# Issuing the weighted values of two key tiles together in a transformer kernel on one core

**Profiler page.** How to read it: one execution, slowest core, us unless ns; L and a number is a source line. 1 busy time by engine, 2 the same in 40 slices (tenths; PEclk the granted TensorE clock), 3 DMA queues, 4 the chain that set the end, 5 groups by cost and what they waited for, 6 DMA issues and landing times. The chain is left out here.

```text
span 3757.6 us, 85257 instructions
## 1 busy us (share of the span) xinstructions
PE 3436.4 (91%) x30724; PEld 2122.8 (56%) x30724; DVE 2622.0 (70%) x7096; ACT 2329.4 (62%) x3699; POOL 1683.0 (45%) x3093
## 2 busy tenths in 40 slices
PE   0499999999999999999999999999999998699999
PEld 0255555555555555555555555555555554477776
DVE  6477777777777777777777777777777774477776
ACT  0167777777777777777777777777777776233333
POOL 3255555555555555555555555555555553000110
PEclk5699999999999999999999999999999999799999
DMA  5444444444444443444444444444444431211110
GB/s 153 104 88 91 90 91 91 91 91 88 88 93 88 90 91 89 91 90 89 92 90 90 90 91 90 90 90 91 90 91 91 90 85 35 64 28 32 31 33 21
DMA packets 181345, 309.28 MB, mean 82 GB/s; under 512 B 32904, under 2 KB 130576, under 8 KB 168096
## 3 DMA queue, kind: packets, MB, share of 16 engines
q1 hardware_dynamic: 180960, 304.23, 36.2%
HBM read 224.39 MB, written 75.55 MB: 80 GB/s over the span
## 5 line engine op out<-in xcount | busy, mean ns | idle before, releaser
L532 DVE TENSOR_REDUCE nmax<-work 128x1 f32<-128x384 f32 (+3 forms) x2816 | 1704.4, 637 | 696.1 <-PE work L344 678.9
L419 ACT ACTIVATE probsT<-scoresT 128x1024 f32<-128x1024 f32 (+3 forms) x2048 | 1373.8, 707 | 702.1 <-PE scoresT L309 695.7
L344 PE MATMUL work<-k_stack,q_stack 128*128 128x128 bf16 (+3 forms) x7168 | 1018.2, 246 | 88.8 <-ACT hT L458 47.1
L309 PE MATMUL scoresT<-q_stack,k_stack 111*128 111x128 bf16 (+3 forms) x7168 | 905.6, 243 | 50.6 <-ACT probsT L419 40.4
L344 PEld LDWEIGHTS work<-k_stack,q_stack 128*128 128x128 bf16 (+1 forms) x7168 | 500.2, 98 | 728.3 <-DVE nmax L532 294.5
L626 POOL TENSOR_TENSOR words<-words 1x1 f32<-1x1 f32 x1024 | 188.5, 184 | 1424.7 <-ACT probsT L419 1416.1
L325 PE MATMUL pv<-probsT,v_padded 128*32 128x512 f32 (+3 forms) x8192 | 763.5, 445 | 0.3 <-POOL probsT L628 0.2
L309 PEld LDWEIGHTS scoresT<-q_stack,k_stack 111*128 111x128 bf16 (+1 forms) x7168 | 553.3, 98 | 262.5 <-ACT probsT L419 112.7
L628 POOL TENSOR_SCALAR_AFFINE_SELECT probsT<-probsT 128x512 f32<-128x512 f32 x1024 | 642.4, 627 | 0.0
L386 PE MATMUL work<-w_of,hT 128*128 128x128 f32 x2048 | 284.6, 282 | 20.4 <-ACT hT L458 20.0
L958 PEld LDWEIGHTS expert_ps<-w_e,hidden 128*128 128x128 f32 x2048 | 242.7, 192 | 71.0 <-ACT hidden L1038 32.4
(11 more groups left out here) (127 smaller groups left out, 3346.7 us busy)
## 6 DMA issues: line engine op xcount, KB each, us to landing
parts_dram<-parts SPq DMA_DIRECT2D x128, 384.0 KB, 3.1
w_of<-wof_dram SPq DMA_DIRECT2D x64, 707.0 KB, 9.0
q_stack<-parts_dram SPq DMA_DIRECT2D x128, 192.0 KB
k_stack<-parts_dram SPq DMA_DIRECT2D x128, 192.0 KB
x_ln<-residual_stream SPq DMA_DIRECT2D x64, 256.0 KB, 7.5
q_stack<-parts_dram SPq DMA_DIRECT2D x128, 128.0 KB
k_stack<-parts_dram SPq DMA_DIRECT2D x128, 128.0 KB
x_res<-residual_stream SPq DMA_DIRECT2D x64, 256.0 KB, 7.4
```

What stands on the lines that cost most here:

```text
L309: last = nc.tensor.matmul(ST[v][:, a, q0 - j * P:q1 - j * P], KS[p][0:rows, h, j * P:(j + 1) * P], QS[p][0:rows, h, q0:q1], start=True, st ...
L344: last = nc.tensor.matmul(out[:, m * width + k0:m * width + k1], QS[p][0:rows, h, i * P:(i + 1) * P], KS[p][0:rows, h, k0:k1], start=True, ...
L419: nc.scalar.activation(PT[:, j, 2 * v:2 * v + 2, 0:width], ST[v][:, :, 0:width], ACT.Exp).then_inc(exp_done, 1)
L532: nc.vector.tensor_reduce(nmax[:, h:h + len(heads), i], src[:, 0:len(heads) * (i + 1) * P].rearrange("p (h c) -> p h c", h=len(heads)), AX ...
```

**Old kernel.**

| | before |
|---|---|
| time, median of 3 runs | 3764.72 us (3763.54 to 3765.86) |
| profiled execution, time | 3759.32 us |
| profiled execution, span | 3757.6 us |
| PE busy | 3436.4 us (91%) |
| DVE busy | 2622.0 us (70%) |
| ACT busy | 2329.4 us (62%) |
| POOL busy | 1683.0 us (45%) |
| 375 us of the steady part (1505 to 1880): PE, DVE, ACT busy | 360.54, 270.51, 267.30 us |
| granted clock in that stretch | 1.00 |
| matmul records of the weighted values, 8192 | 763.5 us busy |

**Task.**

```python
def mha(x, mask, Wi, bi, Wo, bo):          # 16 heads of 8, T = 512
    q, k, v = jnp.split(x @ Wi.T + bi, 3, axis=-1)   # then split in heads
    scores = jnp.einsum('bhqd,bhkd->bhqk', q, k) / math.sqrt(HD)
    scores = scores + mask[None]            # causal, with alibi slopes
    attn = jax.nn.softmax(scores, axis=-1)
    out = jnp.einsum('bhqk,bhkd->bhqd', attn, v)
    return out.transpose(0, 2, 1, 3).reshape(B, T, D) @ Wo.T + bo
for i in range(L):                          # L = 4
    xn = layer_norm(x, ln1_w[i], ln1_b[i])
    x = x + mha(xn, mask, in_proj_w[i], in_proj_b[i], out_proj_w[i], out_proj_b[i])
    xn = layer_norm(x, ln2_w[i], ln2_b[i])
    h = jax.nn.gelu(xn @ ffn1_w[i].T + ffn1_b[i], approximate=False)
    x = x + (h @ ffn2_w[i].T + ffn2_b[i])
```

**Modification.** Before, slot s issued the group of slot s - 2 in its third piece. After, even slots issue none, and odd slots issue the groups of slots s - 3 and s - 2, one right behind the other. In slot 1 these are groups 14 and 15 of the step before. The pairs are thus 512 and 384 columns in slots 3, 7, 11 and 15, and 256 and 128 columns in slots 1, 5, 9 and 13. Nothing else is changed.

```diff
                     for piece, count in enumerate(pieces(s)):
                         if piece < 2 and active(k, u, 0):
                             scores_for_exp(k, u, s, piece)
-                        off, back = (0, s - 2) if s >= 2 else (-1, s + 14)
-                        if piece == 2 and active(k, u, off):
+                        off, back = (0, s - 3) if s >= 3 else (-1, s + 13)
+                        if piece == 2 and s % 2 and active(k, u, off):
                             weighted_values(k, u, off, back)
+                            weighted_values(k, u, off, back + 1)
                         for _ in range(count):
                             if active(k, u, WORK[w][1]):
                                 work(k, u, w)
```

**After the run.** Run time went up by 2.1%.

The changed kernel takes 3842.23 us (median of 4 runs, 3841.42 to 3843.07), the kernel before 3765.04 us beside it: slower by 77 us, ratio 1.0206 with an interval of 1.0188 to 1.0223. The profiled execution of the changed kernel spans 3841.4 us.

What follows compares the result with a forecast made beforehand. The prediction took TensorE to bound the kernel where the change acts. From 3765 us it took off 85 us for joined groups and added 58 us for new waits, giving 3738 us, range 3675 to 3810 us.

Steps and rivals of the forecast that it cites:

- 58 us lost: Steady part: waits from emptied even slots, estimated at 0.9 us in a step, 64 times, about 58 us.
- TensorE bounds the kernel where the change acts, and the others mostly wait for it.: Steady part: TensorE's idle stretches are few and short; time moves by what TensorE saves less what it newly waits.
- Joining two groups saves 0.12 to 0.20 us, 85 us in all.: Odd slots: each joined second group saves 0.12 to 0.20 us; 8 joins, 64 steps, 60 to 100 us, taken as 85.
- The saved entry of 0.08 us: Score matmul ahead of a group: 0.31 us against 0.23 us ahead of other bf16 work, so entering costs 0.08 us.
- The emptied even slot costs 0.5 us ahead of slot 11.: Slot 11: TensorE comes up to 1.00 us earlier, ScalarE is not done; estimated loss 0.5 us in a step.
- All other slots of a step cost 0.4 us together.: Slots other than the slot 11 place: new TensorE waits estimated at 0.4 us together in a step.
- The early time is partly given back by later waits that shrink.: Odd slot: the lost early time comes back as work, in part covered by later waits that shrink; no separate size.
- The way to the other side: Four long bursts: pauses of 0.3 to 0.5 us in most, 1.5 us lost, 0.64 saved; about 3820 us; slower 0.33.

**Why the prediction was wrong.**

The forecast was 3738 us, a gain of 27 us from 85 us saved and 58 us lost. The kernel took 3842 us: 72 us saved and 148 us lost by the rows of a step, with 64 steps.

- **TensorE bounds the kernel where the change acts, and the others mostly wait for it.** Right for most of the step and wrong for a part of it. From the exponentials of slot 8 to those of slot 11 it took 9.14 us before and 9.15 us after, though the weighted values that TensorE issues ahead of slot 11's scores fell from 1.93 to 0.79 us. ScalarE, and GpSimd at the end, set this stretch before the change as well. From slot 12 to slot 13 it was 8.21 us both times, with a group of 256 columns gone from it. Time taken off TensorE there brought nothing, and a group moved out of there had to be covered elsewhere.
- **Joining two groups saves 0.12 to 0.20 us, 85 us in all.** About right. The 512 and 384 column groups took 1.00 and 0.78 us apart and 1.64 us together, the smaller pair 0.14 us less than apart as well, so 1.12 us in a step of eight pairs and 72 us in all on TensorE. Where TensorE doesn't set the time, the kernel got nothing of it. The saved entry of 0.08 us can't be told apart from the waits around it. When the first group was moved forward one piece in the odd slot and no longer joined, the kernel lost 106 us, a bound on the joining and not a measure of it, as the place changed too. The Trainium skill, TensorEngine Tiling (Array Packing), Key Properties, says that changing the tiling mode drains TensorE. The trace agrees with that: a score matmul took 0.31 us to the next start ahead of a group in column tiles and 0.23 us ahead of other work.
- **The emptied even slot costs 0.5 us ahead of slot 11.** Undersized. TensorE came early and waited 1.18 us for ScalarE where it had waited 0.35 us, so 0.83 us more. With ScalarE's four activations in slot 10 made one, that wait fell by 0.82 us, and the kernel got 29 us back, while the same edit gave the kernel before nothing that could be measured: ScalarE then waited 1.99 us in place of 1.16 us for GpSimd.
- **All other slots of a step cost 0.4 us together.** This is the step that failed. They cost 2.31 - 0.83 = 1.48 us, nearly four times as much. New waits of 0.60, 0.35 and 0.20 us for VectorE stand in slots 12, 0 and 2, and another 0.92 us, net of the entries saved, is spread over waits too short to be noted. The estimate looked at the one place with a visible wait and gave no reason for the 0.4 us of the rest. Seen from ScalarE's exponentials, the step grew by 0.39 us from slot 11 to slot 12, where the pair of slot 11 stands, and by 0.81 us from slot 13 to the next slot 8, in spite of six joins there.
- **The early time is partly given back by later waits that shrink.** Too hopeful. Some waits did shrink (for hT from 0.76 to 0.56 us), but the noted waits rose from 1.80 to 3.19 us in a step. The groups of weighted values have no noted idle time before them (0.0 us on the page of the changed kernel), which made them the filler that covered ScalarE and VectorE; the change put the even slot's filler behind the next slot's scores.
- **The way to the other side** was put as 0.3 to 0.5 us of pause at each long burst with joining worth 0.08 us, 3820 us. The direction was this one. The joining was in fact worth more than that, and the pauses much more.

The main cause is the order: the even slot's group of weighted values went behind the next slot's scores, which wait for ScalarE to release their tile, and behind plain scores that wait for VectorE. With two unjoined groups in each odd slot the kernel took 3818.87 us when the first stood ahead of these scores and 3948.32 us when it stood behind them, 129 us for that alone. The move has two sides, and no run parts them. TensorE is early at the odd slot's scores and waits; and it is late with the next slot's, so that ScalarE was idle for 2.47 us ahead of slot 8's exponentials where it had been for 1.61 us. TensorE can't reach past a matmul that waits: the Trainium skill, TensorE: Matmul & The Clock Gate, Step-by-step: what each phase is for, says that matmuls stay in program order and only weight loads are pulled ahead. The trace agrees: at the head of slot 11 TensorE sat idle for 1.18 us (to 1656.27), although the 512-column group, whose exponentials GpSimd had masked by 1652.05 (timeline of POOL), stood further back in its list.

The loss has no single place. With only the pairs of slots 1 and 11 the kernel lost 42 us, with only the other six 38 us, although the stretches from one odd slot's groups to the next had put nearly all of it in the first two. How the 148 us divide between ScalarE's and VectorE's tiles stays open. Of the 55 us that remained with the first group ahead of the scores that wait for ScalarE, 0.36 us in a step lie between the exponentials of slots 12 and 13 and 0.49 us between slot 13 and the next slot 8; which waits make them stays open.

**What to carry to other kernels.**

An engine that works in order and is nearly always busy needs its independent work between the pieces that wait for others; before two such pieces are joined to save a switch, compare the saving (here 0.14 us a pair) with the wait that the filler covered, at each place where it is taken away and not only where a wait is already to be seen. A wait in a periodic schedule that goes away in one place tends to come back at the next: relieving ScalarE took 0.82 us off one wait and 0.38 us off the step. So stretches of a trace that end at the moved instructions do not say what undoing a part will bring, and the two halves have to be run. Marks on another engine, whose list the change leaves alone, tell more: they show which stretches keep their length whatever TensorE is spared (here 9.14 to 9.16 us in eight kernels), and there a saving on TensorE was worth nothing, though it was busy for 91% of the span before the change.

**What the runs showed of the hardware.**

Two groups of four column tiles, one behind the other and with different weights, ran in 1.64 us where they took 1.78 us apart, and in 0.79 us where 0.57 and 0.36 us made 0.93 us: the fixed cost of a group, 0.14 us, is paid once for both, at either size. It was more regular than the forecast's range of 0.12 to 0.20 us supposed. The longer waits did not bring the clock down. The stretch view of the changed kernel (busy us and instructions of PE, PEld, DVE, ACT and POOL, then the granted clock) shows 1.00, as before the change:

```profile
1505.00:1880.00 375.00, 347.60 (x3360) 218.93 (x3359) 264.29 (x658) 260.88 (x413) 193.51 (x366) 1.00 0.41 91
```
